# Making the gated product silu(gate) * up tile by tile, straight from the PSUM bank of the up product

**Profiler page.** How to read it: one execution, slowest core, us unless ns; L and a number is a source line. 1 busy time by engine, 2 the same in 40 slices (tenths; PEclk the granted TensorE clock), 3 DMA queues, 4 the chain that set the end, 5 groups by cost and what they waited for, 6 DMA issues and landing times. The chain is left out here.

```text
span 805.8 us, 9317 instructions
## 1 busy us (share of the span) xinstructions
PE 581.8 (72%) x2903; PEld 444.9 (55%) x2903; DVE 719.3 (89%) x1031; ACT 524.9 (65%) x1159; POOL 564.2 (70%) x382
## 2 busy tenths in 40 slices
PE   2577777778676768586787777785878868766565
PEld 1254556656564657465665556574756646556443
DVE  7334989999999999999999999999999999989733
ACT  3545767677767666767767676768676667664443
POOL 4331869686868687877778687778787787767532
PEclk9968878889898979899898989798989989787766
DMA  3005142333231513233322315132233224330000
GB/s 82 1 7 184 56 144 99 118 100 119 87 131 55 170 53 123 101 107 118 105 68 89 135 54 168 54 118 100 107 112 107 76 79 146 112 118 15 7 7 20
DMA packets 30060, 73.54 MB, mean 91 GB/s; under 512 B 3291, under 2 KB 13628, under 8 KB 30012
## 3 DMA queue, kind: packets, MB, share of 16 engines
q1 hardware_dynamic: 29024, 72.53, 26.9%
q10 hardware_dynamic: 988, 0.43, 0.2%
HBM read 70.33 MB, written 2.62 MB: 91 GB/s over the span
## 5 line engine op out<-in xcount | busy, mean ns | idle before, releaser
L368 POOL TENSOR_TENSOR hC<-hs,BC 128x1024 f32<-128x1024 f32 x128 | 359.6, 2809 | 30.0 <-DVE hs L711 29.3
L711 DVE TENSOR_TENSOR_SCAN hs<-dA_ps,dBx 128x512 f32<-128x512 f32 x176 | 211.4, 1209 | 6.0 <-ACT dA_ps L463 5.7
L463 ACT ACTIVATE dA_ps<-dt,negA 128x255 f32<-128x255 f32 x352 | 151.8, 467 | 53.5 <-DVE hs L711 53.2
L878 PE MATMUL y_ps<-ident,hC 128*128 128x128 f32 x1024 | 146.2, 290 | 16.3 <-POOL hC L368 16.1
L691 DVE TENSOR_TENSOR dBx<-BC,dtx_ps 128x1024 f32<-128x1024 f32 x128 | 152.8, 1194 | 0.0
L878 PEld LDWEIGHTS y_ps<-ident,hC 128*128 128x128 f32 x1024 | 127.4, 151 | 30.2 <-POOL hC L368 20.7
L711 DVE TENSOR_TENSOR_SCAN hs<-dA_sb,dBx 128x512 f32<-128x512 f32 x80 | 110.0, 1407 | 0.0
L892 PE MATMUL f_ps<-wguT,xqT 128*128 128x352 f32 x64 | 35.8, 651 | 62.5 <-ACT xc L521 62.5
L360 POOL TENSOR_TENSOR x_xn<-x_q,x_sc 128x256 f32<-128x256 f32 (+1 forms) x22 | 18.2, 829 | 80.6 <-DVE x_q L617 80.6
L899 PE MATMUL f_ps<-ident,h_xn 128*128 128x128 f32 (+1 forms) x128 | 24.6, 303 | 63.8 <-ACT hqT L498 50.9
L920 PE MATMUL a_ps<-nT,inT 128*128 128x256 f32 x256 | 70.4, 437 | 0.0
(11 more groups left out here) (144 smaller groups left out, 1194.3 us busy)
## 6 DMA issues: line engine op xcount, KB each, us to landing
BC<-bc_rows SPq DMA_DIRECT2D x64, 1024.0 KB, 6.0
fx<-in_L_attn_x_dram SPq DMA_DIRECT2D x16, 128.0 KB, 2.1
out_dram<-yo SPq DMA_DIRECT2D x16, 128.0 KB, 1.9
bc_rows<-bc SPq DMA_DIRECT2D x16, 32.0 KB, 1.5
in_raw<-in_L_attn_in_proj_w_dram ACTq DMA_DIRECT2D x1, 256.0 KB
sg<-in_L_ffn_w_down_dram SPq DMA_DIRECT2D x1, 176.0 KB, 4.0
sg<-in_L_ffn_w_gate_dram SPq DMA_DIRECT2D x1, 128.0 KB, 3.6
sg<-in_L_ffn_w_up_dram SPq DMA_DIRECT2D x1, 128.0 KB, 3.9
```

What stands on the lines that cost most here:

```text
L368: nc.gpsimd.tensor_tensor(hC[b][:], hs[b][:], C.unsqueeze(2).to_broadcast([P, CN, NH, L]), ALU.mult).then_inc(S["hC_ok"], 1)
L463: last = nc.scalar.activation(dst[:, hh, 1:L], dt[p][:, hh, 1:L], ACT.Exp, scale=negA[:, hh, s:s + 1])
L711: nc.vector.tensor_tensor_scan(hs[s][:, j].rearrange(flat), dA.rearrange(flat), dBx[c % 2][:, j].rearrange(flat), 0.0, ALU.mult, ALU.add). ...
L878: last = nc.tensor.matmul(y_ps[:, t, hh * P:(hh + 1) * P], hC[c % RING][:, j, hh, t * P:(t + 1) * P], ident[:], is_transpose=True, start=F ...
```

**Starting point.**

- median of 3 runs: 808.61 us (808.39 to 808.85)
- profiled execution: 807.56 us, span 805.8 us
- mean granted TensorE clock: 0.852 of full speed
- busy: VectorE (DVE): 719.3 us, 89% of the span
- busy: TensorE matmuls (PE): 581.8 us, 72%
- busy: GpSimd (POOL): 564.2 us, 70%
- busy: ScalarE (ACT): 524.9 us, 65%
- VectorE product h, 4 tiles (128x1408): 10 of 1595 ns
- VectorE product h, 2 tiles (128x704): 12 of 895 ns
- ScalarE copy of up, one tile (128x352): 64 of about 450 ns

**Reference program.**

```python
def fp4_linear(x, w):
    xq = fp4_quant_dequant(x)          # block maximum / 6 is the scale, then the nearest of 8 magnitudes
    wq = fp4_quant_dequant(w)
    return jnp.einsum('bsk,nk->bsn', xq, wq)

def _L0_ffn_ref(x, w_gate, w_up, w_down):
    gate = fp4_linear(x, w_gate)       # 128 -> 352
    y = fp4_linear(x, w_up)            # 128 -> 352
    h = jax.nn.silu(gate) * y
    return fp4_linear(h, w_down)       # 352 -> 128

x = x + 0.5 * _L0_ffn_ref(_layernorm(x), w_gate, w_up, w_down)
x = x + _L0_attn_ref(_layernorm(x), ...)   # Mamba: conv, 16 states of 256 channels, scanned over the tokens
x = x + 0.5 * _L0_ffn_ref(_layernorm(x), w_gate, w_up, w_down)
```

**Patch.** The buffer `up` and ScalarE's copy into it go. VectorE's one product per iteration becomes one product per tile, with one operand in SBUF (`sg`) and the other in the PSUM bank of up; it is this product that now reports the bank as emptied (`u_evac`). The products stand at four places among the scans: ahead of the first scan of chunk 2, behind the scan inputs of chunk 3, ahead of the scan inputs of chunk 4, and behind them; each waits for the silu of its tile. The block maxima stay where they were.

```diff
-        up = sb("up", [P, NT, FI])
...
             def gate_up(k, t):
                 act.wait_ge(S["gu_ps"], tiles_before(k.i - 2) + (t - k.body[0] + 1))
-                g, u = gu_banks[(t - k.body[0]) % 2]
+                g, _ = gu_banks[(t - k.body[0]) % 2]
                 nc.scalar.activation(sg[:, t, :], g[:, 0:FI], ACT.Silu).then_inc(S["g_evac"], 1)
-                nc.scalar.copy(up[:, t, :], u[:, 0:FI]).then_inc(S["u_evac"], 1)
...
+            def h_tile(k, q):
+
+                if not (k.body and q < k.body[1] - k.body[0]):
+                    return
+                t = k.body[0] + q
+                dve.wait_ge(S["g_evac"], tiles_before(k.i - 2) + (q + 1))
+                nc.vector.tensor_tensor(h[:, t, :], sg[:, t, :], gu_banks[q % 2][1][:, 0:FI], ALU.mult).then_inc(S["u_evac"], 1)
...
                 scan_state(k, 1, 1)
 
+                h_tile(k, 0)
                 scan_state(k, 2, 0)
                 dBx_chunk(k, 3)
+                h_tile(k, 1)
                 if k.tail:
 
                     dve.wait_ge(S["y_acc"], chunks(i - 1, NC - 1))
...
                 scan_state(k, 2, 1)
 
                 scan_state(k, 3, 0)
+                h_tile(k, 2)
                 dBx_chunk(k, 4)
+                h_tile(k, 3)
                 scan_state(k, 3, 1)
...
                 if k.body:
-                    dve.wait_ge(S["g_evac"], tiles_before(i - 2) + (bb - ba))
                     dve.wait_ge(S["u_evac"], tiles_before(i - 2) + (bb - ba))
-                    nc.vector.tensor_tensor(h[:, ba:bb], sg[:, ba:bb], up[:, ba:bb], ALU.mult).then_inc(S["h_ready"], 1)
-                    block_max(h_am[:, ba:bb], h[:, ba:bb], "h_ready", "h_amax", BF)
+                    nc.vector.tensor_reduce(h_am[:, ba:bb].rearrange("p t b -> p (t b)"), blocks(h[:, ba:bb]), AX.X, ALU.max,
+                                            apply_absolute_value=True).then_inc(S["h_amax"], 1)
```

More of the change, by code:

```diff
@@ L163, in macaron_mamba_kernel @@
         f_bn f_stats f_var f_rstd f_neg f_shift f_norm x_amax x_scd x_inv x_sc x_norm x_mag x_t x_round x_quant
-        x_trans x_evac gu_ps g_evac u_evac h_ready h_amax h_scd h_inv h_sc h_norm h_mag h_t h_round h_quant
+        x_trans x_evac gu_ps g_evac u_evac h_amax h_scd h_inv h_sc h_norm h_mag h_t h_round h_quant
         h_trans h_evac down_ps f_res
```

**Forecast.** VectorE was taken to set the pace in the loop, with ScalarE's chain waited for at both program ends. The terms were summed to about -1.6 us, giving 807.0 us, between 803.5 and 811.5.

**Effect.** Run time went up by 1.6%.

The changed kernel took 821.03 us (median of 4 runs, 819.09 to 821.27) beside 808.50 us for the kernel before: a ratio of 1.0162, 95% interval 1.0143 to 1.0182. It is slower by 1.6%.

A forecast was written before the change was run, and what follows sets the result against it.

The forecast's parts named there:

- With two tiles it is even: Two-tile iterations: replacing VectorE's one product by one per tile was to cost no extra queue time.
- The products ahead of y: First iteration without scans: y would stand behind a product waiting for a silu, +0.5 us.
- The two ends, -2.7 us: Both program ends: dropping ScalarE's copies was to save 0.7 us in three iterations, 0.3 in two, about -2.7 us.
- The wait for the silu of tile 1, +1 us in all: Loop iterations: VectorE reaches tile 1's product under half a microsecond after its silu, sometimes missing that margin; +1 us in all.
- The strongest way to the other side: VectorE waits half a microsecond for tile 1's silu in 16 loop iterations, about 815 us; slower overall got 0.21.
- The split, 0 to 0.2 us in a four-tile iteration: Ten four-tile iterations: four products take 1.65 to 1.8 us instead of 1.63, 0 to 0.2 us more each, about +1 us.
- less crowding beside GpSimd: SBUF: less crowding beside GpSimd without the copy of up may give -0.5 us.

**Why the prediction was wrong.**

The forecast was 807.0 us, the result 821.03 us, 1.6% slower than before.

**The main cause** is the order of three products in VectorE's queue in the iterations with two tiles. There VectorE's product y, which frees TensorE's bank of state sums, stands behind the two new products, behind the wait for the first silu and behind a scan that has become longer. In the second scanning iteration y came 3.10 us later. TensorE waited for it 3.66 us in place of 0.44 and restarted at a granted clock of 0.50 (1.2 GHz). The kernel before restarted at the low level too, but there the clock was back at 1.00 in time for the next eight state sums, which took 1.04 us and took 1.91 here. That iteration became 5.75 us longer. Over the program TensorE waited 20.1 us for y in place of 6.2. With y alone moved back in the kernel before, by two scans, and no other edit, the kernel took 822.15 us, a ratio of 1.0180, and that iteration became 6.09 us longer. With the change kept whole and both products put behind y, it took 802.26 us, a ratio of 0.9940, and that iteration lost nothing. That the wait for the silu costs little by itself shows in the first scanning iteration of the changed kernel: VectorE waited 2.08 us there, no y stands behind the products, the scan behind took 1.29 us, and the iteration lost 0.45 us. Of the clock, the Trainium skill has in "TensorE: Matmul & The Clock Gate", section "What's actually happening", that the idle state runs at 1.2 GHz and the busy one at 2.4 GHz. The trace agrees in the two levels, with a grant of 0.50 behind the wait and 1.00 in the same stretch of the kernel before.

**"With two tiles it is even": this step failed.** The forecast costed the split by the time that products hold VectorE, and asked only how long VectorE itself would be held. It took the two-tile iterations as even, and these are the ones that lost: 5.75, 2.12 and 3.53 us in three of them. What counted was not that time (0.43 us a product; one idle product more per two-tile iteration gave a ratio of 1.0007, interval 0.9995 to 1.0020) but which instruction stood behind it and who waited for that one. The kernel before showed it already: TensorE's wait for y, 0.44 us in the second scanning iteration, meant that y had no slack there.

**The products ahead of y were seen at one place only, and mis-sized there.** The forecast had y standing behind a product that waits for a silu in the first iteration without scans, for +0.5 us. The mechanism was right and its reach was missed: the same queue order stands in each scanning iteration. At the end of the program, where it was forecast, VectorE waited 3.41 us in front of y, and 2.74 us were lost.

**The two ends, -2.7 us: the gain was there, and the order took it.** The table splits one trace of each kernel at the first and the last `dtx`, the product with which a sequence's scan inputs become ready; all moves are in the two-tile iterations alone.

| kernel | first to last `dtx`, us | last `dtx` to the end, us |
|---|---|---|
| before | 634.58 | 94.0 |
| changed | 647.93 | 94.3 |
| changed, first product one scan later | 636.68 | 95.7 |
| changed, y ahead of the products | 641.23 | 90.1 |
| changed, both products behind y | 634.41 | 89.6 |
| before, y alone two scans later | 649.77 | 92.4 |
| before, y alone one scan earlier | 639.67 | 95.6 |
| before, one idle product more | 634.07 | 94.1 |

Without the copies the end is about 4 us shorter where y stands ahead of the products, and no shorter where it stands behind them. These are single traces, and executions of one kernel differed by 1 to 5 us. At the start the first iterations ran ahead, by 1.29 us at the fourth block maximum of x (53.10 in place of 54.39 us), but only 0.07 us was left at the first scan inputs (77.20 in place of 77.27). Over all eight traces that point lies between 75.00 and 77.20 us without the copies and between 76.11 and 78.35 with them, so one pair of traces does not settle this gain.

**The wait for the silu of tile 1, +1 us in all: right in the four-tile iterations.** There it was 0.19 or 0.20 us in six of them (with about 0.26 for tile 0). The strongest way to the other side was this wait, half a microsecond in 16 iterations, 815 us. The sign came true by another way: in the two-tile iterations that carry y it is the silu of tile 0 that VectorE waited for, up to 1.46 us, and what stood behind that wait, the held scan and y, made the loss.

**The split, 0 to 0.2 us in a four-tile iteration: right.** A product held the queue for 0.44 us, four 1.76 us in place of 1.63. Yet the iteration went from 44.43 to 44.36 us, while VectorE's operations on SBUF became shorter. The rows by form of the two kernels (busy us, mean ns), before:
```profile
L711 DVE TENSOR_TENSOR_SCAN hs<-dA_sb,dBx 128x512 f32<-128x512 f32 x80 | 110.0, 1407 | 0.0
...
L613 DVE SCALAR_TENSOR_TENSOR h_q<-h_m,h_xn 128x1408 f32<-128x1408 bf16 x10 | 23.0, 2300 | 0.0
```
and after:
```profile
L709 DVE TENSOR_TENSOR_SCAN hs<-dA_sb,dBx 128x512 f32<-128x512 f32 x80 | 103.8, 1313 | 0.0
L611 DVE SCALAR_TENSOR_TENSOR h_q<-h_m,h_xn 128x1408 f32<-128x1408 bf16 x10 | 17.2, 1717 | 0.0
```
That is 6.2 and 5.8 us less, where the forecast had 0.5 us for less crowding beside GpSimd. VectorE's waits for ScalarE's decay factors rose at the same time, from 5.7 to 16.1 us. That the change itself made these operations shorter is not shown: the second group took 17.9 us as well in the kernel before with y alone two scans later.

**The sum.** The forecast's terms (+1 and +1, -2.7, +0.5, -0.5) add up to -0.7 us and not to the -1.6 it took; that would have made 807.9 us and does not touch the failed step.

**What stays open.** The late y is enough for the loss, but it is not the only way to one. With y ahead of the products, where TensorE waited for it 1.3 us in all, the kernel took 806.44 us, and yet the stretch between the first and the last `dtx` was 6.65 us longer than before; in it six scans that VectorE began behind GpSimd's product took 2.21 to 2.88 us. With y alone put between the two scans of the kernel before, the scan behind it took 3.30 us and the kernel 0.8% longer. How the loss of the changed kernel divides between the late y and these held scans is not known; the two overlap, for y alone late made that stretch 15.19 us longer and the change with an early y 6.65, against 13.35 for the change as it is. That the bank of up now comes free by VectorE's product is not the cause: TensorE's waits for that came to 8.7 us in place of 7.1, and to 9.4 in the fastest kernel. The 2.02 us of the first four-tile iteration are not explained by y: with both products behind y in the two-tile iterations that iteration still lost 1.58 us. In both kernels VectorE waited there for the silu of tile 0, 1.45 and 1.46 us, and the scan behind it took 2.35 us.

**What to carry to other kernels.**

An instruction put into the queue of a busy engine delays everything behind it, so ask not only what it costs there but which of the next instructions another engine waits for; here a product that hands a bank back to TensorE had no slack, as TensorE already waited 0.44 us for it, and the products ahead of it belonged behind it. A step that repeats in all iterations has to be costed in each kind of iteration by the wait that ends last there, for a kind that is bound by another chain can lose far more than the main kind gains: here 5.75 us in one iteration against 0.07. And a new wait in an in-order queue is best put behind what others wait for.

**What the runs showed of the hardware.**

Beside two scans of VectorE that follow each other without a break GpSimd's product took 3.27 us. Where a short gap let GpSimd's product begin 0.13 us ahead of the second scan, it took 2.34 us and the scan 3.30, ending 1.09 us after it; a gap in which the scan began 0.05 us ahead changed nothing (1.22 us for the scan, 3.32 for GpSimd's product). So in these runs the order of two starts a tenth of a microsecond apart went with which engine paid. That agrees with the Trainium skill, "SBUF — State Buffer", section "Who interferes with whom": a VectorE instruction with two inputs in SBUF contends with a GpSimd instruction that reads SBUF, and the order of issue decides which of the two is blocked.
